# The first states of a recurrence: written by ScalarE for two steps at a time into a ring of four product tiles, in place of a VectorE copy in each step

**Profiler page.** One profiled execution on the slowest core, in us unless ns is written; L12 is line 12 of the kernel. 1 busy time (PEld: TensorE's weight loads), 2 busy tenths in 40 slices (PEclk: granted clock), 3 DMA queues, 4 the chain that ended last, 5 costly groups with the idle time before them and its releaser, 6 DMA issues.

```text
span 641.2 us, 7265 instructions
## 1 busy us (share of the span) xinstructions
PE 527.9 (82%) x2168; PEld 320.4 (50%) x2168; DVE 434.5 (68%) x814; ACT 229.9 (36%) x393; POOL 244.8 (38%) x256
## 2 busy tenths in 40 slices
PE   1798769899888799899878798899878797588983
PEld 0233124455465565455556564454555565357972
DVE  3446996843999937854999937854999916526741
ACT  2041015174323335274323343274323313255531
POOL 1133550432545510545554510545554510163442
PEclk9878899799999979799999998799999977698985
DMA  9301001010000001012000101012000001000000
GB/s 331 125 9 42 0 4 66 2 29 20 1 1 1 32 22 34 0 35 81 1 1 2 33 22 33 0 41 74 1 0 1 0 16 34 0 33 1 2 1 33
DMA packets 9745, 18.63 MB, mean 29 GB/s; under 512 B 1712, under 2 KB 6128, under 8 KB 9712
## 3 DMA queue, kind: packets, MB, share of 16 engines
q1 hardware_dynamic: 8624, 14.85, 7.1%
q10 hardware_dynamic: 1088, 3.41, 1.4%
HBM read 13.01 MB, written 2.10 MB: 24 GB/s over the span
## 4 chain that ended last, share of the span: by engine, by line
PE 41%; DVE 33%; issue 15%; ACT 5%; POOL 3%; DMA 1%; DVEq 1%; SPq 0%; POOLq 0%; ACTq 0%
PE bank L898 16%; PE bank L908 9%; DVE aS L679 6%; DVE xm L699 5%; DVE aS L677 5%; DVE Sr L688 5%; DVE nmx L704 4%; PE bank L1105 2%; PE bank L987 2%; ACT qd L577 2%; POOL xm L353 2%; PE bank L919 2%; PE bank L891 2%; DMA rowt<-rows 1%; PE bank L946 1%
## 5 line engine op out<-in xcount | busy, mean ns | idle before, releaser
L347 POOL TENSOR_TENSOR pr<-Sr,rT 128x512 f32<-128x512 f32 x64 | 81.2, 1268 | 134.9 <-DVE Sr L688 134.9
L987 PEld LDWEIGHTS bank<-Vd,xm 128*128 128x128 f32 x512 | 66.8, 201 | 69.7 <-issue 66.2
L454 ACT ACTIVATE xm<-xm 128x512 f32<-128x512 f32 x64 | 40.3, 630 | 158.3 <-POOL xm L353 158.3
L987 PE MATMUL bank<-Vd,xm 128*128 128x18 f32 x512 | 68.5, 268 | 33.2 <-DVE On L713 32.3
L688 DVE TENSOR_TENSOR_SCAN Sr<-wS,aS 128x512 f32<-128x512 f32 x64 | 87.8, 1371 | 5.7 <-DVE aS L679 0.8
L946 PE MATMUL bank<-pr,Ct 128*128 128x512 f32 x128 | 71.7, 644 | 9.8 <-POOL pr L347 9.8
L353 POOL TENSOR_TENSOR xm<-xm,nmx 128x512 f32<-128x512 f32 x64 | 66.6, 1041 | 27.7 <-DVE nmx L704 26.0
L966 PE MATMUL bank<-kd,qd 128*128 128x256 f32 x256 | 68.8, 392 | 4.9 <-ACT qd L577 4.3
L898 PE MATMUL bank<-xm,Wt 128*128 128x512 f32 (+1 forms) x144 | 67.8, 612 | 2.4 <-DVE tj L666 2.4
L329 POOL TENSOR_TENSOR xm<-tj,xs 128x512 f32<-128x512 f32 x24 | 27.7, 1177 | 110.1 <-DVE tj L666 89.3
L966 PEld LDWEIGHTS bank<-kd,qd 128*128 128x128 f32 x256 | 47.4, 192 | 16.6 <-ACT qd L577 8.2
(11 more groups left out here) (125 smaller groups left out, 774.7 us busy)
## 6 DMA issues: line engine op xcount, KB each, us to landing
xt<-x SPq DMA_DIRECT2D x5, 512.0 KB, 3.4
ct<-ctxT SPq DMA_DIRECT2D x4, 512.0 KB, 3.3
hid<-x SPq DMA_DIRECT2D x4, 512.0 KB, 3.5
Wt<-wpack ACTq DMA_DIRECT2D x1, 1856.0 KB, 12.5
out<-x SPq DMA_DIRECT2D x3, 512.0 KB, 2.7
Wt<-wpack ACTq DMA_DIRECT2D x1, 1024.0 KB, 7.4
mt<-mask SPq DMA_DIRECT2D x8, 128.0 KB, 2.7
xn<-sx SPq DMA_DIRECT2D x16, 64.0 KB, 2.3
```

The costliest lines, as they stand in the source:

```text
L347: eng.tensor_tensor(pr[:, t % 2, :, :], Sr[:, t % 3, :, :], rT[:, t // 8, :, :], MUL).then_inc(q_pr, 1)
L987: m = mm(bank[OB][:, 18 * i:18 * i + 18], PTs[:, t % 2, 2 * i:2 * i + 2, :].rearrange("p k s -> p (k s)"), Vd[:, bb, 2 * h + i % 2, :, :]. ...
```

**Starting point.**

| | before |
|---|---|
| time, median of 3 runs | 645.25 us (644.68 to 645.9) |
| span of the profiled execution | 641.2 us |
| TensorE matmul busy | 527.9 us (82%) |
| VectorE busy | 434.5 us (68%) |
| GpSimd busy | 244.8 us (38%) |
| ScalarE busy | 229.9 us (36%) |
| chain of waits, by engine | PE 41%, DVE 33%, issue 15%, ACT 5%, POOL 3% |

**Reference program.**

```python
s0 = state[:, 2:2 + s_].reshape(b, h, s_, s_)
def step(s, rkvw):
    r_t, k_t, v_t, w_t = rkvw
    a = k_t[..., :, None] * v_t[..., None, :]
    out = jnp.einsum('bhi,bhij->bhj', r_t, u * a + s)
    s = a + w_t[..., :, None] * s
    return (s, out)
_, out = jax.lax.scan(step, s0, rkvw)
```

**Change tried.** The product tile `aS` grows from two buffers to four. ScalarE writes column 0 for two steps with one instruction (16 values per partition): for steps 0 to 3 in part one, and for steps `t + 2` and `t + 3` at each even step `t` from 2 to 12 of part two, once the scans that last read those buffers are done. VectorE's copy and its wait for the load of the start values go; the scan waits for ScalarE's count.

```diff
-        aS = sb("aS", [P, 2, GB, L])
+        aS = sb("aS", [P, NA, GB, L])          # NA = 4
...
-            sp.wait_ge(d_s0, NST)
+            sp.wait_ge(a_s0, NST // 2)
             load_s(1)
...
-                sp.wait_ge(d_s0, g * NST)
+                sp.wait_ge(a_s0, g * (NST // 2))
                 load_s(g)
...
+            def first_states(g, t):
+                h, j = divmod(t, 8)
+                if t == 0:
+                    act.wait_ge(ld_s, g * 16 + 16)
+                act.wait_ge(d_sc, g * NST + max(t + 2 - NA, 0))
+                eng.activation(aS[:, t % NA:t % NA + 2, :, 0], s0t[:, h, :, j:j + 2].rearrange("p b j -> p j b"),
+                               ACT.Copy).then_inc(a_s0, 1)
...
             # ScalarE, part one, after decays and value_parts
+                if a is not None:
+                    for t in range(0, NA, 2):
+                        first_states(a, t)
...
             # ScalarE, part two
                 for t in range(NST):
+                    if r is not None and t % 2 == 0 and 2 <= t and t + NA - 2 < NST:
+                        first_states(r, t + NA - 2)
...
             # VectorE, recur
-                eng.tensor_copy(aS[:, t % 2, :, 0], s0t[:, h, :, j]).then_inc(d_s0, 1)
                 dve.wait_ge(p_vr, n + 1)
-                eng.tensor_tensor(aS[:, t % 2, :, 1:L], b(t % 2, "time")[:, :, 0:L - 1], kT[:, h, :, 0:L - 1], MUL).then_inc(d_a, 1)
+                eng.tensor_tensor(aS[:, t % NA, :, 1:L], b(t % 2, "time")[:, :, 0:L - 1], kT[:, h, :, 0:L - 1], MUL).then_inc(d_a, 1)
...
                 dve.wait_ge(d_a, n + 1)
-                dve.wait_ge(d_s0, n + 1)
+                dve.wait_ge(a_s0, g * (NST // 2) + t // 2 + 1)
                 fl = "p b l -> p (b l)"
                 eng.tensor_tensor_scan(Sr[:, t % 3, :, :].rearrange(fl), wS[:, h, :, :].rearrange(fl),
-                                       aS[:, t % 2, :, :].rearrange(fl), 0.0, MUL, ADD).then_inc(d_sc, 1)
+                                       aS[:, t % NA, :, :].rearrange(fl), 0.0, MUL, ADD).then_inc(d_sc, 1)
...
             # VectorE, end of part one
-                    dve.wait_ge(ld_s, a * 16 + 16)
```

More of the change, by code:

```diff
@@ L46 @@
 NPART, PQ = 3, 32
+NA = 4
 M_G, M_K, NMASK = 0, 4, 8
@@ L203, in xattn_kernel @@
              "p_g a_th a_hi d_lo a_mid q_lo ld_vst d_xm d_g2 d_z p_us d_uv").split())
-        (p_vr, d_s0, d_a, d_sc, q_pr, p_rd, p_o, a_oc, a_sq) = map(sem, "p_vr d_s0 d_a d_sc q_pr p_rd p_o a_oc a_sq".split())
+        (p_vr, a_s0, d_a, d_sc, q_pr, p_rd, p_o, a_oc, a_sq) = map(sem, "p_vr a_s0 d_a d_sc q_pr p_rd p_o a_oc a_sq".split())
         (p_var, d_vs, d_vi, a_sd, p_rg, a_rg, p_sp, d_t1, d_t2, d_og, p_wo, d_x1, d_mixc, p_fk, a_rk, a_kk, p_fr, a_tr, p_fv, d_y1,
```

**Outcome.** New time over old: 0.9589, so faster.

The kernel after takes 617.38 us (median of 4 runs, 615.82 to 620.35) against 644.96 us for the kernel before (median of 4, 644.15 to 645.9). The ratio is 0.9589, with a 95% interval of 0.9553 to 0.9626: 27.6 us less.

A forecast was written before the change was run, and what follows sets the result against it. VectorE was taken to bound each part-two step with both recurrence and attention. From 645.25 us, 27.7 (held copies) and 1 (other copies) came off and 2 (losses) went on: about 618 us, with 8 chances in 10 for 611 to 627.

The forecast's parts named there:

- a hold by that pass: Steps with averages: copy ends at 324.19, GpSimd's subtraction at 324.16; read as a copy held until GpSimd is through.
- 36 held copies: Three parts two, 12 steps with averages each: product follows the copy's start by 0.77 us, so 27.7 us gained.
- 28 other copies: Copies outside the steps with averages: they cost at most 0.15 us each, so removing them gains 0 to 4 us.
- 1 to 3 us lost to TensorE's thin slack and to scans that touch the end of GpSimd's pass: Steps with averages: TensorE slack of 0.16 us and scans touching GpSimd's pass by 0.07 us cost 1 to 3 us.
- The sum: Whole kernel: 645.25 - 27.7 - 1 + 2 = about 618 us.
- The main term: The 36 steps with averages in three parts two: 36 x 0.77 = 27.7 us gained.
- TensorE keeps 0.16 us of slack: Steps with averages: TensorE's 0.93 us wait less 0.77 leaves 0.16 us, so VectorE still sets the step, but barely.
- The way to a slower kernel: Three parts two: ScalarE's scan waits delay exponentials and bank copies, 1 us in each of 48 steps, about 666 us; slower 0.04.

**Why the prediction was right.**

**The main cause.** In each step with averages VectorE's copy of eight values came right behind the start of GpSimd's subtraction of the maximum (a pass of 1.04 us) and was held until that pass ended. It took 0.86 us where a free copy takes 0.14 to 0.17. VectorE sets these steps, so its order shortened by 0.77 us in 36 of them: the three stretches that hold them lost 26.2 us of the 26.4 us between the two profiled spans (the medians lie 27.6 us apart).

- *The prediction read the copy's 0.86 us as a hold by that pass, from one coincidence of two ends (0.03 us apart).* It stands. With the copy issued ahead of GpSimd's pass, the kernel took 614.29 us instead of 641.96; with a one-element maximum in its place, 612.87; with GpSimd's pass cut from 1.04 to 0.40 us (six of eight heads left out), 614.97, and the copy's end moved with the pass; with one more copy beside GpSimd's product of the scan's result and `r`, added to the kernel after, 645.32 us (617.38 without it), and each added copy took 0.88 us. The trace before shows it a second time, in the order of the starts. In steps two to four of the same parts two, without averages, the copy starts 0.16 to 0.17 us ahead of the pass and takes 0.16 to 0.17 us. Behind the averages it starts 0.21 us after the pass, and there all 36 copies end 0.03 to 0.04 us after it. A step without averages, and the last instruction of the averages in a step with them:

```profile
315.10 0.16 DVE L677 COPY aS<-s0t 128x8 f32<-128x8 f32 x1
...
315.26 1.04 POOL L353 TENSOR_TENSOR xm<-xm,nmx 128x512 f32<-128x512 f32 x1
...
323.19 0.22 DVE L713 TENSOR_TENSOR On<-bank,ri 128x64 f32<-128x64 f32 x1
```

  The Trainium skill (SBUF — State Buffer, "Who interferes with whom") says that whichever of the two engines issues first keeps the shared ports for the whole instruction and the other blocks fully. By that rule, the traces agree.
- *36 held copies, each of which kept the product back by 0.77 us: 27.7 us.* This was the size, nearly. The time from the start of the averages' last instruction to the start of the product shrank from 0.91 us (323.19 to 324.10) to 0.14 us (311.56 to 311.70), in all 36 steps by the same 0.77 us. Some 26 us of the 27.7 us arrived.
- *28 other copies, 0 to 4 us, counted as 1.* This small term was too large: about 0.3 us arrived. In the first steps of each part two with both, before the averages begin, first scan to fourth went from 10.29 to 10.22 us. In the part two without attention the stretch went from 35.92 to 35.84 us. The copies there took 0.14 us, but the scan behind them was itself held by GpSimd's product. Two timelines show it; the kernel before:

```profile
62.30 0.14 DVE L677 COPY aS<-s0t 128x8 f32<-128x8 f32 x1
...
62.46 1.26 POOL L347 TENSOR_TENSOR pr<-Sr,rT 128x512 f32<-128x512 f32 x1 [1.16 <-DVE Sr L688]
63.06 1.74 DVE L688 TENSOR_TENSOR_SCAN Sr<-wS,aS 128x512 f32<-128x512 f32 x1
```

and the kernel after:

```profile
61.54 0.65 DVE L694 TENSOR_TENSOR aS<-bank,kT 128x504 f32<-128x504 f32 x1
...
61.70 1.27 POOL L349 TENSOR_TENSOR pr<-Sr,rT 128x512 f32<-128x512 f32 x1 [1.16 <-DVE Sr L703]
62.23 1.82 DVE L703 TENSOR_TENSOR_SCAN Sr<-wS,aS 128x512 f32<-128x512 f32 x1
```

  In both, the scan ends 1.08 us after the product (64.80 against 63.72, 64.05 against 62.97). Without the copy it starts 0.07 us earlier beside the product and lasts 0.08 us longer.
- *1 to 3 us lost to TensorE's thin slack and to scans that touch the end of GpSimd's pass, counted as 2.* This step failed: in the steps with averages the scans stayed at 1.22 to 1.23 us, and TensorE went on waiting for the averages. A loss of about the same size, some 1.7 us, has another form. In the two parts two that run inside the loop, every second step with averages is 0.10 us longer (scan to scan 312.46 to 316.14, 3.68 us, against 3.58). The view of the line where the scan waits for ScalarE's count shows register operations of VectorE's sequencer, eight in each of these two parts two; the old wait on the copy had none:

```profile
L701 DVEq ALU_OP  x14: 40/40/40, 301.3 to 481.9; - x14
L701 DVEq FUSED_REGOPS  x2: 46/46/46, 294.6 to 431.4; - x2
```

  The longer steps are those in which a new count is waited for. They make up some 1.2 us. The kernel with the added copy, which has this wait, shows them too, and the kernel before and the three kernels built from it do not; that the register operations are the cause was not tried. In the first of the three parts one step lasted 3.93 us, with 0.44 us in which VectorE waited for nothing that the profile shows; its cause stays open.
- *The sum.* Its terms as written give 618.55 us, told as about 618, against 617.38 measured. The main term carries the forecast. Its nearness is in part luck: the 1 us of the other copies hardly came, and the 2 us of loss came from another place.
- *TensorE keeps 0.16 us of slack, so VectorE still sets the step.* It held: TensorE's wait for the averages measured 0.16 and 0.26 us in the two steps shown.
- *The way to a slower kernel: ScalarE's waits for the scan hold back its exponentials.* It did not come. ScalarE's 32 instructions take 0.22 us each, and its idle time ahead of them, 25.0 us, lies in the part two without attention. In the parts two with both its idle time before the exponentials, 34.6 to 34.8 us in each, ended with GpSimd's subtraction.

**What the change did not need.** Neither ScalarE nor the ring of four is the cause of the gain: the copy kept on VectorE with two buffers, only moved ahead of the averages, gave a ratio of 0.9568 (0.9511 to 0.9626), against 0.9589 (0.9553 to 0.9626) for the whole change. The intervals do not tell the two apart; by the traces the moved copy took 25.0 us out of the three stretches, and the whole change 26.2.

**What to carry to other kernels.**

A tiny instruction with a long and steady duration can be a wait in disguise: compare its end with the ends of the other engines, and its duration with that of the same instruction elsewhere (0.86 against 0.14 to 0.17 us here). The hold showed as busy time and not as idle time: the 64 copies counted as 35.3 us of VectorE's work. Before work is moved to another engine, see whether the order or the kind of operation avoids the hold: here one moved line was worth nearly as much as a new producer, a ring and a semaphore. And an engine's shorter order gives next to nothing where its next instruction is held by the same neighbour, as in the part two without attention.

**What the runs showed of the hardware.**

A scan over two tiles in SBUF was held like the copy. Alone it takes 1.22 us; started while GpSimd's product ran it took 1.68 to 1.82 us, and in the two timelines above it ended 1.08 us after the product. The product of `k` with a PSUM bank, one input in SBUF, kept its 0.67 us beside GpSimd's pass. The Trainium skill (SBUF — State Buffer, section "Who interferes with whom") says that a VectorE instruction with two inputs in SBUF contends with a GpSimd instruction that reads SBUF, and one with at most one such input does not, outside the modes that use two ports. By that rule, both agree.

The stretches between the parts two vary by more than many changes are worth. In the kernel after, two of them with the same VectorE work (47.27 us busy) lasted 78.04 us at a mean granted clock of 0.96 and 82.70 us at 0.90, a mean over the two levels of 1.2 and 2.4 GHz. In the kernel before they lasted 80.25 us at 0.91 and 80.95 us at 0.94, so the mean clock does not order them all. The 26.2 us are therefore read from the stretches that hold the change, where the clock was 1.00 in both kernels.
